# Cross-attention and FFN, two layers: 64x64 quarter transposes of the probabilities into two PSUM banks, a new order of the work, and one SyncE wait

**Profiler page.** The page is one execution under the profiler, slowest core; times in us unless marked ns, Lnnn a source line. Parts: engine busy times, 40 slices in busy tenths (PEclk is TensorE's granted clock), DMA queues, the critical chain, the costliest instruction groups (busy, mean ns, idle before and its releaser), DMA issues.

```text
span 63.4 us, 1978 instructions; the slowest of 8 cores (61.9 to 63.4 us)
## 1 busy us (share of the span) xinstructions
PE 58.4 (92%) x804; PEld 44.6 (70%) x804; DVE 45.5 (72%) x139; ACT 35.1 (55%) x81; POOL 15.7 (25%) x40
## 2 busy tenths in 40 slices
PE   4999989999999999999999999999999799989920
PEld 1338659967577699689996997766869589464910
DVE  1066080299999999895597239999999966799940
ACT  2602403709979899841504957597996346037700
POOL 5146000110080295410066002009206030230100
PEclk9999999999999999999999999999999999999998
DMA  0847999971000700997820000000000000000002
GB/s 0 228 88 259 304 215 329 355 178 67 0 0 18 222 18 0 269 271 146 266 97 0 0 0 10 5 0 0 0 10 0 0 10 0 0 0 0 0 11 71
DMA packets 2264, 5.47 MB, mean 86 GB/s; under 512 B 272, under 2 KB 752, under 8 KB 2256
## 3 DMA queue, kind: packets, MB, share of 16 engines
q1 hardware_dynamic: 2112, 5.22, 30.0%
q10 hardware_dynamic: 144, 0.13, 0.6%
HBM read 5.22 MB, written 0.13 MB: 84 GB/s over the span
## 4 chain that ended last, share of the span: by engine, by line
DVE 36%; PE 35%; DMA 14%; SPq 4%; issue 4%; ACT 2%
DMA w_in<-in_L_ffn_W 14%; DVE row_max L831 7%; DVE probs L834 7%; PE psum L372 6%; DVE row_sum L842 6%; PE psum L411 4%; PE psum L427 3%; PE psum L394 3%; PE psum L312 3%; PE psum L357 3%; PE psum L383 3%; PE psum L280 3%; PE psum L326 2%; DVE row_inv L846 2%; DVE ln_st L809 2%
## 5 line engine op out<-in xcount | busy, mean ns | idle before, releaser
L612 POOL TENSOR_TENSOR probs<-probs,row_inv 128x512 f32<-128x512 f32 x5 | 5.7, 1145 | 14.8 <-DVE row_inv L846 14.8
L312 PEld LDWEIGHTS psum<-xnT,wq_sb 128*128 128x128 f32 x64 | 7.6, 192 | 1.6 <-issue 1.1
L280 PE MATMUL psum<-cT,wk_sb 96*128 96x256 f32 x32 | 8.4, 391 | 0.1
L372 PEld LDWEIGHTS psum<-wo_sb,oT 128*128 128x128 f32 x64 | 7.6, 191 | 1.3 <-ACT oT L548 1.1
L372 PE MATMUL psum<-wo_sb,oT 128*128 128x128 f32 x64 | 8.1, 277 | 0.0
L312 PE MATMUL psum<-xnT,wq_sb 128*128 128x128 f32 x64 | 7.9, 276 | 0.3 <-DMA wq_sb<-in_L_xattn_Wq 0.3
L548 ACT ACTIVATE xnT<-psum 128x128 f32<-128x128 f32 x8 | 2.1, 276 | 10.6 <-PE psum L303 10.6
L750 POOL TENSOR_TENSOR ln_rs<-ln_ve,neg_half 128x1 f32<-128x1 f32 x8 | 4.8, 609 | 12.2 <-DVE ln_ve L593 12.2
L633 ACT ACTIVATE probs<-probs,ln_rs 128x512 f32<-128x512 f32 x8 | 5.7, 719 | 2.5 <-DVE probs L834 2.4
L280 PEld LDWEIGHTS psum<-cT,wk_sb 96*128 96x128 f32 x32 | 5.7, 197 | 1.8 <-DMA wk_sb<-in_L_xattn_Wk 1.3
L548 ACT ACTIVATE qT<-psum 128x512 f32<-128x512 f32 x7 | 4.0, 590 | 4.1 <-PE psum L312 4.1
(11 more groups left out here) (81 smaller groups left out, 97.5 us busy)
## 6 DMA issues: line engine op xcount, KB each, us to landing
wo_sb<-in_L_xattn_Wo SPq DMA_DIRECT2D x2, 512.0 KB, 8.8
wv_sb<-in_L_xattn_Wv SPq DMA_DIRECT2D x2, 384.0 KB, 6.0
we_sb<-in_L_ffn_We SPq DMA_DIRECT2D x1, 576.0 KB, 7.8
wq_sb<-in_L_xattn_Wq SPq DMA_DIRECT2D x2, 256.0 KB, 7.1
wq_sb<-in_L_xattn_Wq SPq DMA_DIRECT2D x1, 512.0 KB, 4.4
w_in<-in_L_ffn_W SPq DMA_DIRECT2D x1, 452.0 KB, 8.8
wk_sb<-in_L_xattn_Wk SPq DMA_DIRECT2D x2, 192.0 KB, 4.2
wk_sb<-in_L_xattn_Wk SPq DMA_DIRECT2D x1, 384.0 KB, 10.8
```

The costliest lines, as they stand in the source:

```text
L280: last = pe.matmul(dst[:, n * TOKENS:(n + 1) * TOKENS], wk_sb[l][:, j * P:(j + 1) * P], cT[:, :], start=True, stop=True)
L312: last = pe.matmul(dst[:, n * P:(n + 1) * P], wq_sb[l][:, j * P:(j + 1) * P], xnT[2 * l][:, t, :], start=True, stop=True)
L372: last = pe.matmul(dst[:, 0:D], oT[t][:, j, :], wo_sb[l][:, j, :], start=(not second and n == 0), stop=(second and n == HALF - 1))
L612: engine.tensor_tensor(half_probs(t, i), half_probs(t, i), r.unsqueeze(2).to_broadcast([P, 2 * HALF, NK]), ALU.mult).then_inc(probs_ready[ ...
```

**Timings so far.**

- time, median of 3: 66.6 us (65.79 to 66.7)
- time of the profiled execution: 65.17 us
- its span, cores 61.9 to 63.4: 63.4 us
- TensorE matmul busy: 58.4 us (92%), 804 matmuls
- TensorE weight load busy: 44.6 us (70%)
- VectorE busy: 45.5 us (72%)
- ScalarE busy: 35.1 us (55%)
- GpSimd busy: 15.7 us (25%)
- granted TensorE clock, mean of the cores: 0.995 to 1.0
- chain that ended last: VectorE 36%, TensorE 35%, DMA 14%
- VectorE `row_max` (x16), `probs` (x16), `row_sum` (x8): 413, 410, 674 ns each
- VectorE `row_inv`, normalising a half; GpSimd the same: 0.20, 0.56; 1.15 us each
- VectorE, the two `ternary` steps: 2.2 us (22.56 to 24.73) and 1.6 us (27.88 to 29.48)

**Task.**

```python
# x: 32 x 64 x 128, context: 32 x 64 x 96; 16 heads of 64; all float32
def xattn(x, context, Wq, Wk, Wv, Wo, bo):
    q, k, v = heads(x @ Wq), heads(context @ Wk), heads(context @ Wv)
    attn = softmax(einsum('bqhd,bkhd->bhqk', q, k) / sqrt(64))
    return einsum('bhqk,bkhd->bqhd', attn, v).reshape(B, 64, 1024) @ Wo + bo

def ffn0(x, W1, b1, W2, b2):          # ternary weights, 128 -> 512 -> 128
    return gelu(x @ ternary(W1).T + b1) @ ternary(W2).T + b2

def ffn1(x, Wg, bg, We, be):          # 8 experts, the best two of each token
    g = top2_renormalised(softmax(x @ Wg + bg))
    return sum_e(g[e] * (x @ We[e].T + be[e]))

x = x + xattn(layernorm(x), ctx, L0...)
x = x + ffn0(layernorm(x), L0...)
x = x + xattn(layernorm(x), ctx, L1...)
x = x + ffn1(layernorm(x), L1...)
```

**Patch.**

- The transpose of a pair of heads, one 128x128 `transpose`, becomes four `matmul` calls of 64x64 with a part of the identity, placed in different quarters. Their results go to two banks by `a ^ b`, and `pT` has that as an axis of its own. Each half of eight heads now takes two banks of 256 columns and two moves of 128x256 in place of one of 128x512.
- `heads_out` waits for both moves and reads the new layout; its products are otherwise the same.
- The lists of all engines are in another order. Layer 0 takes tile 1, half 0 first; more of the next layer's keys and values stand ahead of `up(0)`; both `ternary` calls follow the last probabilities.
- SyncE loads `wv` of layer 1 with no wait, and the last three weights behind one wait, for the first transposed probabilities.

```diff
--- before.py
+++ after.py
+
+        pT = [sb(f"pT{t}", [P, HP, 2, NQ]) for t in range(T)]
         oT = [sb(f"oT{t}", [P, HP, P]) for t in range(T)]
         hT = sb("hT", [P, T, FC, P])
         g_logit, g_top = sb("g_logit", [P, T, E]), sb("g_top", [P, T, 8])
@@ -124,27 +125,31 @@
...
@@ -224,10 +229,9 @@
             sp.dma_start(w2_in[:, :], w2).then_inc(ld_w[1], 16)
             sp.dma_start(wo_sb[0][:, :, :], wo[0]).then_inc(ld_o[0], 16)
             sp.dma_start(wk_sb[1][:, :], wk[1]).then_inc(ld_k1, 16)
-
-            filled(sp, "pT", 0, 0, 1)
             sp.dma_start(wv_sb[1][:, :], wv[1]).then_inc(ld_v[1], 16)
-            filled(sp, "mix", 0, 0)
+
+            filled(sp, "pT", 0, 1, 0, 0)
             sp.dma_start(wq_sb[1][:, :], wq[1]).then_inc(ld_q1, 16)
             sp.dma_start(wo_sb[1][:, :, :], wo[1]).then_inc(ld_o[1], 16)
             sp.dma_start(we_sb[:, :, :], we).then_inc(ld_e, 16)
@@ -331,14 +335,20 @@
             def turn_probs(l, t, i):
                 if new(pe, probs_ready[t][i], l + 1):
                     pe.wait_ge(probs_ready[t][i], l + 1)
-                dst = begin("pT", l, t, i)
+
+                dst = [begin("pT", l, t, i, x) for x in range(2)]
                 for n in range(HALF):
-                    last = pe.transpose(dst[:, n * P:(n + 1) * P], probs[t][:, i * HALF + n, :, :], ident[:, :])
-                finish(last, "pT", l, t, i)
+                    for a, b in ((0, 0), (1, 1), (0, 1), (1, 0)):
+                        rows = slice(b * NQ, (b + 1) * NQ)
+                        last = pe.matmul(dst[a ^ b][a * NK:(a + 1) * NK, n * NQ:(n + 1) * NQ],
+                                     probs[t][rows, i * HALF + n, a, :], ident[rows, rows], start=True, stop=True)
+                        if n == HALF - 1 and (a, b) in ((1, 1), (1, 0)):
+                            finish(last, "pT", l, t, i, a ^ b)
 
             def heads_out(l, t, i):
 
-                emptied(pe, "pT", l, t, i)
+                for x in range(2):
+                    emptied(pe, "pT", l, t, i, x)
                 for p in range(2):
                     emptied(pe, "v", l, t, p)
                 halves = (l, t) in HALVES
@@ -353,10 +363,10 @@
                     column = (n if halves else j) * NQ
                     for b in range(PB):
                         for a in range(2):
-                            p, q = a ^ b, b * NQ
+                            p = a ^ b
                             last = pe.matmul(dst[b][p * DH:(p + 1) * DH, column:column + NQ],
                                              v[l][a * NK:(a + 1) * NK, t, p, j, :],
-                                             pT[t][a * NK:(a + 1) * NK, j, q:q + NQ], start=True, stop=True)
+                                             pT[t][a * NK:(a + 1) * NK, j, p, :], start=True, stop=True)
                         if last_part and n == HALF - 1:
                             finish(last, *names[b])
@@ -452,67 +462,67 @@
             if new(pe, one16_ready, 1):
                 pe.wait_ge(one16_ready, 1)
             keep_busy(7, WARM_UP)
+            keys(0, 1)
+            turn_normed(0, 0)
+            turn_normed(0, 1)
             keys(0, 0)
-            turn_normed(0, 1)
-            turn_normed(0, 0)
-            keys(0, 1)
+            keys(0, 2)
             keys(0, 3)
-            keys(0, 2)
+            queries(0, 1, 0)
             queries(0, 0, 0)
             queries(0, 0, 1)
-            queries(0, 1, 1)
+            scores(0, 1, 0)
             scores(0, 0, 0)
             scores(0, 0, 1)
+            queries(0, 1, 1)
+            values(0, 1, 1)
+            values(0, 0, 0)
+            values(0, 0, 1)
+            scores(0, 1, 1)
+            turn_probs(0, 1, 0)
+            weight_sums()
+            keys(1, 1)
             values(0, 1, 0)
-            values(0, 0, 1)
-            queries(0, 1, 0)
-            weight_sums()
-            values(0, 0, 0)
-            scores(0, 1, 0)
-            scores(0, 1, 1)
+            values(1, 0, 0)
             turn_probs(0, 0, 0)
+            heads_out(0, 1, 0)
             turn_probs(0, 0, 1)
-            keys(1, 2)
+            turn_probs(0, 1, 1)
             heads_out(0, 0, 0)
             heads_out(0, 0, 1)
-            values(0, 1, 1)
+            heads_out(0, 1, 1)
+            mix(0, 0, 0)
             mix(0, 0, 1)
-            mix(0, 0, 0)
-            turn_probs(0, 1, 0)
-            turn_probs(0, 1, 1)
-            keys(1, 1)
-            heads_out(0, 1, 1)
-            heads_out(0, 1, 0)
+            mix(0, 1, 0)
+            mix(0, 1, 1)
+            keys(1, 0)
             turn_normed(1, 0)
-            mix(0, 1, 1)
+            values(1, 0, 1)
             up(0)
-            mix(0, 1, 0)
...
             down(1, 1)
+            queries(1, 0, 0)
+            queries(1, 0, 1)
+            turn_normed(2, 1)
+            scores(1, 0, 0)
             scores(1, 0, 1)
-            scores(1, 0, 0)
-            turn_normed(2, 1)
+            queries(1, 1, 0)
+            queries(1, 1, 1)
+            values(1, 1, 1)
+            scores(1, 1, 0)
             values(1, 1, 0)
-            queries(1, 1, 1)
-            queries(1, 1, 0)
-            values(1, 0, 1)
-            scores(1, 1, 0)
-            turn_probs(1, 0, 1)
             turn_probs(1, 0, 0)
             scores(1, 1, 1)
+            turn_probs(1, 0, 1)
+            heads_out(1, 0, 0)
             heads_out(1, 0, 1)
-            heads_out(1, 0, 0)
-            values(1, 1, 1)
             mix(1, 0, 0)
             mix(1, 0, 1)
             turn_probs(1, 1, 0)
...
@@ -569,8 +579,10 @@
         def queries_out(engine, l, t, i):
             half_out(engine, "q", qT[t], l, t, i)
 
-        def probs_out(engine, l, t, i):
-            half_out(engine, "pT", pT[t], l, t, i)
+        def probs_out(engine, l, t, i, x):
+            filled(engine, "pT", l, t, i, x)
+            move_out(engine, pT[t][:, i * HALF:(i + 1) * HALF, x, :],
+                     bank("pT", l, t, i, x)[:, 0:HALF * NQ].rearrange("p (j q) -> p j q", j=HALF), "pT", l, t, i, x)
 
...
+            probs_out(act, 0, 1, 0, 1)
+            probs_out(act, 0, 1, 0, 0)
+            exponent(0, 1, 1)
+            keys_out(act, 1, 1)
             values_out(act, 0, 1, 0)
-            values_out(act, 0, 0, 0)
-            values_out(act, 0, 0, 1)
-            probs_out(act, 0, 0, 0)
-            probs_out(act, 0, 0, 1)
-            exponent(0, 1, 0)
-            exponent(0, 1, 1)
+            values_out(act, 1, 0, 0)
+            probs_out(act, 0, 0, 0, 0)
+            probs_out(act, 0, 0, 0, 1)
+            half_heads_out(act, 0, 1, 0, 0)
+            probs_out(act, 0, 0, 1, 1)
+            probs_out(act, 0, 1, 1, 1)
+            half_heads_out(act, 0, 0, 0, 1)
             half_heads_out(act, 0, 0, 1, 1)
             half_heads_out(act, 0, 0, 1, 0)
-            half_heads_out(act, 0, 0, 0, 1)
-            half_heads_out(act, 0, 0, 0, 0)
-            keys_out(act, 1, 2)
-            values_out(act, 0, 1, 1)
             load_table(ACT.Gelu)
-            probs_out(act, 0, 1, 1)
-            keys_out(act, 1, 1)
+            half_heads_out(act, 0, 1, 1, 1)
             half_heads_out(act, 0, 1, 1, 0)
...
@@ -782,20 +797,21 @@
                 pool.wait_ge(consts, 2)
             inverse_root(0, 0)
             inverse_root(0, 1)
+            add_bias(0, 0)
+            normalise(pool, 0, 1, 0)
+            normalise(pool, 0, 0, 0)
+            normalise(pool, 0, 0, 1)
+            inverse_root(1, 0)
             add_bias(0, 1)
-            normalise(pool, 0, 0, 1)
-            normalise(pool, 0, 1, 0)
-            normalise(pool, 0, 1, 1)
-            add_bias(0, 0)
-            inverse_root(1, 0)
+            inverse_root(1, 1)
             add_bias(1, 0)
-            inverse_root(1, 1)
             add_bias(1, 1)
...
             abs_sum(dve, 0)
+            shift(0, 1, 0)
             shift(0, 0, 0)
+            sums(0, 1, 0)
             shift(0, 0, 1)
             sums(0, 0, 0)
+            shift(0, 1, 1)
             sums(0, 0, 1)
-            normalise(dve, 0, 0, 0)
-            shift(0, 1, 0)
-            shift(0, 1, 1)
+            sums(0, 1, 1)
+            normalise(dve, 0, 1, 1)
             thresholds()
-            sums(0, 1, 0)
-            sums(0, 1, 1)
+            half_heads_out(dve, 0, 1, 0, 1)
+            probs_out(dve, 0, 0, 1, 0)
+            probs_out(dve, 0, 1, 1, 0)
+            half_heads_out(dve, 0, 0, 0, 0)
+            ternary(1)
             ternary(0)
             add_residual(1, 0)
             variance(dve, 1, 0)
-            probs_out(dve, 0, 1, 0)
             normed(1, 0)
-            half_heads_out(dve, 0, 1, 1, 1)
-            half_heads_out(dve, 0, 1, 0, 0)
-            ternary(1)
             add_residual(1, 1)
             variance(dve, 1, 1)
...
-            sums(1, 0, 0)
-            variance(dve, 2, 1)
-            normalise(dve, 1, 0, 0)
             shift(1, 1, 0)
+            probs_out(dve, 1, 0, 0, 0)
```

(136 more changed lines are left out.)

**Estimate beforehand.** The prediction took TensorE, busy 92% of the span, as the bound; quarters +0.9, two moves -0.4, order -0.9 and earlier loads nothing gave -0.4 us, from 66.6 to 66.2 us, range 64.8 to 67.8.

**Effect.** New time over old: 1.104, so slower.

The changed kernel takes 72.19 us (median of 10, 71.06 to 73.47), the kernel before 66.65 us beside it (65.26 to 66.94). Executions of one kernel fall into a faster and a slower group (the kernel before near 65.5 and near 66.8 us), so the ratio is that of the faster groups alone, 1.104 (95% interval 1.096 to 1.111), and further down the lowest time stands beside the median. The profiled execution took 71.42 us.

What follows compares the result with a forecast made beforehand.

Steps and rivals of the forecast that it cites:

- The earlier loads were not waited for: nothing.: SyncE's weight loads for layer 1, issued earlier: no engine had waited for them, so they change the time by nothing.
- The strongest way to slower: Layer 1's values ahead of `up(0)` and the later residual delay its scores 1 us; quarters' 0.9 us stays unhidden: 68.2 us.
- The order gives back 0.9 us: Layer 0's last probabilities come 1.7 us sooner, at about 22.4 us; 0.9 us of that is stalls TensorE loses.
- Quarters cost 0.11 us a half on TensorE: Transposes as 64x64 quarter products on TensorE: each half costs 0.11 us more, eight halves 0.9 us.
- The two moves: -0.4 us: Moves of transposed probabilities: pairs at 381 ns replace 597 ns; a half is ready 0.2 us sooner, about -0.4 us.

**Why the prediction was wrong.**

**The main cause.** The change made the kernel 5.5 us slower because TensorE ran out of instructions. Its code is brought in blocks, packets of 16 KB in the profile's instruction queue, over the same DMA engines as the data. The change issues three weight loads, 1.6 MB, at 18.5 us where they had waited until 24.4 us, and the new order brings TensorE to the end of a block at 23.3 us, while they fill the DMA engines (219 to 338 GB/s until 26 us). On the slowest core the packet with the next block started at 25.60 us, 7.5 us after TensorE had entered the block before; with the loads out of the way this took 0.6 to 2.5 us. TensorE stood still for 4.74 us in the middle of a run of transposes whose inputs were ready, and then ran at half clock until 32 us, which cost another 1.5 us (94 products of heads and 32 projection matmuls in 2.5 + 4.2 us, against 1.55 + 3.7 us at full clock). With only these three loads put back behind the first output projection, the kernel took 67.95 us in place of 72.19: 4.2 of the 5.5 us (4.0 by the lowest runs, 67.05 and 71.06). That the pause is code is shown in two ways. With 20 small matmuls added to the warm-up, both pauses came 19 and 20 matmul records earlier in the program, at the same count of instructions. And in all traces each pause of this kind in layer 0 ended 0.9 to 1.7 us after the packet of its block had landed, while boundaries crossed without a pause had their packet at least 1.2 us before.

**The step that failed: "The earlier loads were not waited for: nothing."** The prediction asked only whether somebody waits for the loaded weights. Nobody does. It did not ask what else uses the DMA engines in the 8 to 10 us in which the loads are in flight. TensorE's own code does, and late code cost 4.74 us of standing still and 1.5 us of half clock on the slowest core. The signs were in the profile before: an instruction queue that moves 0.10 MB during the run. The price cannot be read from there, as the kernel before has no pause; but the risk had to be priced in the range, whose upper end, 67.8 us, lay 4.4 us under the result. The strongest way to slower that it named, layer 1's scores pushed back with nothing hidden, 68.2 us, is not what happened: with the order and the two moves alone layer 1's first row maxima came 0.2 to 0.5 us later, not 1 us.

**"The order gives back 0.9 us": wrong in size.** The new order does bring the last probabilities of layer 0 sooner (22.37 us against 24.07 us; 22.4 was forecast). With whole transposes and late loads, so that only the order and the two moves are left of the change, the kernel took 66.28 us beside 66.77 us, lowest runs 65.18 and 65.30: nothing. The gain at the end of layer 0's softmax, about 1.7 us when counted from VectorE's first row maxima, had turned into a loss of 0.2 to 0.5 us by the first row maxima of layer 1, as the residual came later (on one core at 26.94 us, before the change at 25.14 us). Worse, the early arrival is what makes the early loads dear: in the old order, where the block ends at 26.8 us, the same loads gave 66.23 us (lowest 65.90) and pauses of 0 to 1.15 us.

**"Quarters cost 0.11 us a half on TensorE": wrong in size, and right to expect a cost, for another reason.** 64 quarter matmul records take 0.93 us and the eight whole transposes that they replace took 0.87 us: 0.03 us a half, 0.2 us in all, not 0.9. The prediction priced them by the products of heads, 1.09 us for 64 records; these take 16 to 17 ns a record also in an unbroken run (96 in 1.55 us), a quarter transpose 14.5 ns. What quarters do cost is code: 224 more matmul records, each with its weight load, so that a block that holds 126 of them is used up in 3.0 us where 3.3 to 4.3 us pass until the next is there. With late loads and quarters every core paused for 0.4 to 1.0 us at such a boundary while the DMA engines were idle, and the kernel took 67.95 us; with whole transposes the pauses were gone and it took 66.28 us (lowest runs 67.05 and 65.18). These pauses, and the 0.6 and 0.9 us that two cores lost at a boundary before, are a part of that difference of 1.7 to 1.9 us; the rest is not accounted for. Under early loads the quarters add about 1.2 us (72.19 against 71.04 us, lowest 71.06 and 69.57, on different chips, so roughly).

**"The two moves: -0.4 us": not seen.** On ScalarE they take 381 ns each as forecast, and the run with only moves and order changed shows no gain that could be told from zero.

**How the parts add up.** They do not add: early loads cost 0.6 to 0.9 us in the old order (lowest 65.90 and median 66.23 us, against 65.30 and 65.42 us, the lowest of the kernel before), 4.4 to 4.8 us in the new one with whole transposes (lowest 69.57 and 65.18, medians 71.04 and 66.28 us), and 4.0 to 4.2 us with quarters. The latest of two things counts at each boundary, when TensorE gets there and when the block does. Taking SyncE's wait away altogether did not help either: 71.83 us, with the pause at the boundary before. The pauses differ from core to core with the moment at which the packet gets through: in the changed kernel it started 0.6 to 7.5 us after TensorE had entered the block before, and the three cores on which it moved ahead of the loads' first packet had no pause at that boundary. What stays open: the trace shows when a packet moves and not when it is asked for; what fills the 0.9 to 1.7 us between its landing and the next matmul is not shown; and on which core it gets ahead of the loads can't be foretold from these runs.

**What to carry to other kernels.**

A load that nobody waits for is not free: ask what else crosses the DMA engines while it is in flight, TensorE's own instructions above all. Place bulk loads ahead of stretches of long instructions (here the projections and keys, 115 to 215 ns a matmul record), not ahead of dense stretches of small ones (15 to 17 ns a record), and count records: a pause with the reason "issue", in the middle of a run and at one and the same record on every core that has it, points to late code, and the packets of the profile's instruction queue in that stretch confirm it. Splitting one matmul into several small ones that take the same time still shortens the life of a block of code.

**What the runs showed of the hardware that was not expected.**

- TensorE's code boundaries stood behind the 216th, 340th and 466th matmul record, 124 and 126 apart. Where TensorE had to stop at one, 3.3 to 4.3 us had passed since the one before although no load was in flight: 0.6 to 1.6 us until the packet of 16 KB started, 0.9 to 1.4 us of the packet, and 1.3 to 1.7 us until the next matmul.
- Under the weight loads (200 to 400 GB/s) a block's packet took no longer (0.9 to 1.8 us) but started later, up to 7.5 us after the boundary before. That gave pauses of up to 4.7 us, different on each core that runs the same program.
- Behind such a pause the granted clock fell to 0.5 on many cores (for 3.5 us behind 4.74 us, for over 6 us behind 1.76 us), but not on all: with whole transposes and early loads a core that had paused 2.6 us kept 1.000.
- Four 64x64 quarter products, eight matmul records, took no less time than one 128x128 transpose, one record: 0.93 us for 64 records against 0.87 us for eight.
